# One edge tile in 15 of a graph network, gathered by GpSimd or copied by column on ScalarE and VectorE

### What is the reference?

```python
def _egnn_conv(x, src, dst, edge_attr, W_msg, W_edge, W_root, b):
    msg = x[src] @ W_msg + edge_attr @ W_edge
    agg = jax.ops.segment_max(msg, dst, num_segments=x.shape[0])
    agg = jnp.where(jnp.isneginf(agg), 0.0, agg)
    return agg + x @ W_root + b
...
def _L1_gnn_ref(x, ...):                      # third layer
    h = jax.nn.relu(edge_attr @ W1.T + b1)
    w = h @ W2.T + b2
    msg = w * x[src]
    agg = jax.ops.segment_sum(msg, dst, num_segments=x.shape[0])
    return jax.nn.relu(x @ Ws.T + bs + agg @ Wn.T + bn)
...
h = jnp.maximum(_layernorm(x), 0.0)
x = x + _L0_gnn_ref(h, ...)                   # two _egnn_conv, leaky relu after each
h = jnp.maximum(_layernorm(x), 0.0)
x = x + _L1_gnn_ref(h, ...)
```

### What was edited?

GpSimd no longer gathers the last tile of the last batch of a round (`POOL_TILES` is 5, 5, 4). The transposed features of all nodes stay in SBUF (`feat_all`, 96 rows and two of ones, 12,544 columns). For the 128 edges of that tile SyncE loads the source indices into one row, ScalarE and VectorE load them into registers, up to 32 at a time, and copy one column of `feat_all` per edge into `col_rows`, which has two sides used in turn. In the first two layers TensorE multiplies these columns by the message weights on top of the edge term; in the third it turns them, and VectorE copies the turned tile into the ring. ScalarE copies its columns in three pieces, one after each batch's other work; VectorE copies a piece after the first batch, one after the second, and one ahead of the third. The loops that have a side are unrolled by two rounds. ScalarE no longer makes masks or copies digits; VectorE reads `keep` and `digits` in place. The trip of the transposed features through device memory is gone.

```diff
+MAX_REGS = 32
+ACT_COLS = [[(0, 40), (40, 72), (72, 104)], [(0, 32), (32, 64), (64, 96)], [(0, 28), (28, 56), (56, 80)]]
+DVE_COLS = [[(104, 112), (112, 120), (120, 128)], [(96, 108), (108, 120), (120, 128)],
+            [(80, 96), (96, 112), (112, 128)]]
...
+COL_R, COL_C = RING - 1, SB - 1
+POOL_TILES = [SB - (r == COL_R) for r in range(RING)]
...
+        feat_cols = feat_all[:, :].rearrange("d (p t) -> d t p", t=NT)
...
+        def copy_columns(kind, copy, side, begin, end):
+            for first in range(begin, end, MAX_REGS):
+                stop = min(first + MAX_REGS, end)
+                _, cols = nc.values_load_multi_w_load_instructions(
+                    idx_row[0:1, first:stop], engines=[kind], min_val=0, max_val=N - 1,
+                    skip_runtime_bounds_check_because="src holds node numbers")
+                for lane, col in zip(range(first, stop), cols):
+                    last = copy(col_rows[:, side, lane:lane + 1], feat_all[0:D, bass.ds(col, 1)])
+            return last
...
@@ SyncE, edge phase, for r in range(RING)
-                            sp.wait_ge(gathered[k][r], (i + 1) * 16 * SB)
+                            sp.wait_ge(gathered[k][r], (i + 1) * 16 * POOL_TILES[r])
                             load_src(k, (i + 1) * RING + r, r)
+                            sp.wait_ge(act_copied[k], i * RING + r + 1)
+                            load_idx(i + 1, *ACT_COLS[k][r], act_idx_loaded[r])
+                            if r == RING - 1:
+                                sp.wait_ge(dve_copied[k], (i + 1) * RING)
+                                load_idx(i + 1, DVE_COLS[k][0][0], P, dve_idx_loaded)
...
@@ GpSimd, edge phase
-                        for c in range(SB):
+                        for c in range(POOL_TILES[r]):
                             pool.indirect_dma_start(
...
@@ TensorE, first two layers
+                        if r == COL_R:
+                            pe.wait_ge(act_copied[k], (i + 1) * RING)
+                            pe.wait_ge(dve_copied[k], (i + 1) * RING)
+                            last = nc.tensor.matmul(term[r][:, COL_C * D:COL_C * D + D], col_rows[:, side, :],
+                                                    MSG_W[k][:, :], start=False, stop=True)
...
@@ ScalarE, edge phase, for r in range(RING)
-                        copy = nc.scalar.activation(keep_ring[:, r, :], source, ACT.Identity,
-                                                    bias=far_below[:, 0:1], scale=FLT_MAX)
-                        if k == 0:
-                            copy = nc.scalar.copy(digit_ring[:, r, :, :], digits[:, :, bass.ds(b * SB, SB)])
...
+                        act.wait_ge(act_idx_loaded[r], (k * ITERS + i + 1) * 16)
+                        if not early:
+                            act.wait_ge(term_ready[k], (i - 2) * RING + COL_R + 1)
+                        copy_columns(mybir.EngineType.Activation, nc.scalar.copy, side, *ACT_COLS[k][r]
+                                     ).then_inc(act_copied[k], 1)
...
@@ VectorE, setup
+                v.memset(feat_all[D:D + 2, :], 1.0).then_inc(s_feat_ones, 1)
...
@@ VectorE, edge phase, for r in range(RING)
+                        if r == RING - 1:
+                            copy_lanes(i, r, side, early)
...
+                        if k == 2 and r == COL_R:
+                            v.tensor_copy(rows_ring[:, r, COL_C, :], turned_ps[:, 0:D]).then_inc(cols_kept, 1)
...
                             v.scalar_tensor_tensor(out=state_ring[:, r, c, :], in0=before_this,
-                                                   scalar=keep_ring[:, r, c:c + 1], in1=rows_ring[:, r, c, :],
+                                                   scalar=keep[:, bass.ds(b * SB + c, 1)], in1=row,
...
+                        if r < RING - 1:
+                            copy_lanes(i, r, side, early)
```

More of the change, by code:

```diff
@@ L65 @@
 FAR = float(1 << 20)
-assert NT % (NB * NRING) == 0 and NITERS > 3 and ITERS > 3
+assert NT % (NB * NRING) == 0 and NITERS > 3 and ITERS == HEAD + 2 * PAIRS + TAIL and HEAD % 2 == 1
 def gnn_program(nc, x, src, dst, ea32, ea17, w1_msg, w1_root, w1_edge, w2_msg, w2_root, w2_edge,
@@ L84, in gnn_program @@
         running = dram("running", [P * T + 1, D])
-        feat_dram = [dram(f"feat_dram{k}", [D, NPAD]) for k in range(3)]
         node_row_dram = dram("node_row_dram", [HI, P], I32)
@@ L119, in gnn_program @@
         hid_ring = sb("hid_ring", [D + 1, RING, SB * P])
+        idx_row = sb("idx_row", [1, P], I32)
+        col_rows = sb("col_rows", [D, 2, P])
         row_ring = sb("row_ring", [P, NRING, NB], I32)
@@ L167, in gnn_program @@
         tail_ps, shift_ps, whole_ps, before_ps = bank[3], bank[4], bank[5], bank[6]
+        turned_ps = bank[5]
         tr_ps = bank[0:2]
@@ L202, in gnn_program @@
         LAYERS = range(3)
-        src_loaded = [[sem(f"src_loaded_{k}_{r}") for r in range(RING)] for k in LAYERS]
-        attr_loaded = [[sem(f"attr_loaded_{k}_{r}") for r in range(RING)] for k in LAYERS]
+        src_loaded = [sem(f"src_loaded_{r}") for r in range(RING)]
+        attr_loaded = [sem(f"attr_loaded_{r}") for r in range(RING)]
         gathered = [[sem(f"gathered_{k}_{r}") for r in range(RING)] for k in LAYERS]
-        dumped = [[sem(f"dumped_{k}_{r}") for r in range(RING)] for k in LAYERS]
+        dumped = [sem(f"dumped_{r}") for r in range(RING)]
         gather_turn = sem("gather_turn")
-        keep_copied = [sem(f"keep_copied_{k}") for k in LAYERS]
         term_ready = [sem(f"term_ready_{k}") for k in LAYERS]
@@ L212, in gnn_program @@
         scanned = [sem(f"batch_scanned_{k}") for k in LAYERS]
+        act_idx_loaded = [sem(f"scalar_indices_loaded_{r}") for r in range(RING)]
+        dve_idx_loaded = sem("vector_indices_loaded")
+        cols_kept = sem("turned_columns_kept")
+        act_turn, dve_turn, idx_turn = sem("scalar_turn"), sem("vector_turn"), sem("index_turn")
+        act_copied = [sem(f"columns_copied_by_scalar_{k}") for k in LAYERS]
+        dve_copied = [sem(f"columns_copied_by_vector_{k}") for k in LAYERS]
         state_init = [sem(f"state_init_{k}") for k in LAYERS]
@@ L243, in gnn_program @@
         root_kept = sem("root_terms_kept")
-        feat_stored = {k: [sem(f"features_stored_{k}_{q}") for q in range(NRING)] for k in (0, 1, 2)}
-        prev_loaded = {k: [sem(f"features_loaded_{k}_{q}") for q in range(NRING)] for k in (1, 2, 3)}
+        s_feat_ones = sem("feature_ones_rows_ready")
         store_ready = [sem(f"store_rows_ready_{k}") for k in PHASES]
@@ L264, in edge_loop, with sided_loop @@
                 body(i, False)
+        def sided_loop(eng, body):
+            for i in range(HEAD):
+                body(i, i % 2, i == 0, i < 2, False)
+            with eng.Fori(0, PAIRS) as j:
+                body(j * 2 + HEAD, 1, False, False, False)
+                body(j * 2 + (HEAD + 1), 0, False, False, False)
+            for i in range(ITERS - TAIL, ITERS):
+                body(i, i % 2, False, False, i == ITERS - 1)
         def node_loop(eng, body):
@@ L269, in node_loop, with skewed_steps @@
                 body(i, False)
+        def skewed_steps(iters, ring, lead, follow, start=None):
+            steps = iters * ring
+            lead(0, 0, True)
+            for b in range(steps):
+                i, r = divmod(b, ring)
+                if start:
+                    start(i, r, i == 0)
+                if b + 1 < steps:
+                    lead((b + 1) // ring, (b + 1) % ring, b + 1 < ring)
+                follow(i, r, i == 0)
         def skewed_loop(eng, iters, ring, lead, follow, ahead=1, start=None):
@@ L292, in skewed_loop, with node_tile @@
                 body(i, False, iters - i)
-        def node_batch_t(i, q):
-            return bass.ds((i * NRING + q) * (NB * P), NB * P)
+        feat_cols = feat_all[:, :].rearrange("d (p t) -> d t p", t=NT)
+        def node_tile(rows, i, q, c, n=1):
+            return feat_cols[0:rows, bass.ds((i * NRING + q) * NB + c, n), :]
+        def copy_columns(kind, copy, side, begin, end):
[7 more added lines that the diff above has]
+            return last
         def node_cols(i, q):
@@ L356, in node_phase @@
                     sp.wait_ge(s_noderow_w, 16)
[L357 to L361, removed]
                 skewed_loop(sp, NITERS, NRING, loads, stores, ahead=NRING + 1)
             def load_src(k, b, r):
-                sp.dma_start(src_ring[:, r, :], src[:, bass.ds(b * SB, SB)]).then_inc(src_loaded[k][r], 16)
+                sp.dma_start(src_ring[:, r, :], src[:, bass.ds(b * SB, SB)]).then_inc(src_loaded[r], 16)
             def load_attr(k, b, r):
@@ L369, in load_attr, with load_idx @@
                 sp.dma_start(attr_ring[0:width, r, :], attr[:, bass.ds(b * (SB * P), SB * P)]
-                             ).then_inc(attr_loaded[k][r], 16)
+                             ).then_inc(attr_loaded[r], 16)
+            def load_idx(i, begin, end, loaded):
```

(91 more changed lines are left out.)

62 lines of the change are left out of this document (30 added, 32 removed).

### What does the profiler show before the change?

One profiled execution on the slowest core, in us unless ns is written; L12 is line 12 of the kernel. 1 busy time (PEld: TensorE's weight loads), 2 busy tenths in 40 slices (PEclk: granted clock), 3 DMA queues, 4 the chain that ended last, 5 costly groups with the idle time before them and its releaser, 6 DMA issues.

```text
span 12679.8 us, 138413 instructions
## 1 busy us (share of the span) xinstructions
PE 7050.6 (56%) x26735; PEld 5559.1 (44%) x26735; DVE 5478.1 (43%) x13727; ACT 1286.7 (10%) x4110; POOL 9474.2 (75%) x9984
## 2 busy tenths in 40 slices
PE   5545455454545533333333333347777777777777
PEld 4444444444444533333333333335555555555555
DVE  6555555555555333333333333343333333333332
ACT  1000000000000000000000000011111111111111
POOL 5777777777777677777777777767777777777777
PEclk5555555555555555555555555555555555555555
DMA  3333333333333333333333333333333333333333
GB/s 116 92 92 92 92 92 92 92 92 92 91 92 92 107 92 92 92 92 92 92 92 92 92 92 92 92 106 87 86 87 86 86 87 86 87 87 86 86 87 93
DMA packets 980877, 1162.54 MB, mean 92 GB/s; under 512 B 504974, under 2 KB 752752, under 8 KB 980602
## 3 DMA queue, kind: packets, MB, share of 16 engines
q0 software_dynamic: 319200, 490.93, 20.0%
q1 hardware_dynamic: 661546, 671.36, 15.8%
q10 hardware_dynamic: 112, 0.04, 0.0%
HBM read 651.86 MB, written 509.46 MB: 92 GB/s over the span
## 4 chain that ended last, share of the span: by engine, by line
POOL 43%; issue 35%; DMA 11%; DVE 10%; POOLq 1%; PE 0%; SPq 0%; DVEq 0%; ACT 0%; ACTq 0%
POOL rows_ring L441 41%; DMA rows_ring<-table,src_ring 10%; DVE state_ring L971 7%; DVE rows_ring L956 3%; POOL agg L476 2%; POOLq L263 0%; PE bank L531 0%; PE bank L506 0%; SPq L345 0%; DVEq L955 0%; DMA agg<-running,row_ring 0%; DMA fix_vals<-running,fix_row 0%; POOLq L439 0%; DMA running<-fix_vals,fix_row 0%; DVE act_t L850 0%
## 5 line engine op out<-in xcount | busy, mean ns | idle before, releaser
L441 POOL DMA_INDIRECT rows_ring<-table,src_ring x9675 | 9172.6, 948 | 3066.5 <-issue 2785.6
L586 PE MATMUL bank<-w_edge_sb,attr_ring 32*128 32x96 f32 x12900 | 3150.5, 427 | 2459.1 <-DMA attr_ring<-in_ea 2458.1
L956 DVE TENSOR_TENSOR rows_ring<-bank,rows_ring 128x480 f32<-128x480 f32 x1935 | 1272.8, 658 | 6392.4 <-DMA rows_ring<-table,src_ring 6392.4
L586 PEld LDWEIGHTS bank<-w_edge_sb,attr_ring 32*128 32x128 f32 x12900 | 2842.9, 324 | 2701.9 <-issue 2611.1
L971 DVE SCALAR_TENSOR_TENSOR state_ring<-state_ring,keep_ring,rows_ring 128x96 f32<-128x96 f32 x9675 | 3114.3, 322 | 445.3 <-DVE rows_ring L956 126.6
L604 PE MATMUL bank<-attr_ring,w_h_sb 18*96 18x512 f32 x1290 | 1297.4, 1107 | 928.8 <-DMA attr_ring<-in_ea 926.6
L594 PE MATMUL bank<-lo_hot,hi_hot 128*98 128x128 bf16 x3225 | 496.2, 318 | 2019.9 <-DVE hi_hot L950 2019.9
L617 PE MATMUL bank<-w_e_sb,hid_ring 97*128 97x96 f32 x6450 | 1579.1, 432 | 0.0
L617 PEld LDWEIGHTS bank<-w_e_sb,hid_ring 97*128 97x128 f32 x6450 | 1423.6, 328 | 178.8 <-issue 178.8
L594 PEld LDWEIGHTS bank<-lo_hot,hi_hot 128*98 128x98 bf16 x3225 | 360.1, 194 | 2175.5 <-DVE hi_hot L950 2175.5
L749 ACT ACTIVATE keep_ring<-keep_mul,far_below 128x5 f32 (+1 forms) x1290 | 385.5, 299 | 7624.8 <-DVE state_ring L971 7618.2
(11 more groups left out here) (100 smaller groups left out, 986.7 us busy)
## 6 DMA issues: line engine op xcount, KB each, us to landing
running<-state_ring SPq DMA_DIRECT2D x1935, 240.0 KB, 2.0
rows_ring<-table,src_ring POOLq DMA_INDIRECT x9675, 2.5
attr_ring<-in_ea SPq DMA_DIRECT2D x1290, 80.0 KB, 2.2
src_ring<-in_src SPq DMA_DIRECT2D x1935, 2.5 KB, 1.7
attr_ring<-in_ea SPq DMA_DIRECT2D x645, 45.0 KB
feat_dram<-feat_t SPq DMA_DIRECT2D x42, 336.0 KB, 3.4
prev_t<-feat_dram SPq DMA_DIRECT2D x42, 336.0 KB, 3.6
table<-store SPq DMA_DIRECT2D x28, 336.0 KB, 2.8
```

Source lines behind the costliest of these rows:

```text
L441: pool.indirect_dma_start(rows_ring[:, r, c, :], None, table[k][:, :], bass.IndirectOffsetOnAxis(ap=src_ring[:, r, c:c + 1], axis=0),).the ...
L586: last = nc.tensor.matmul(term[r][:, c * D:c * D + D], attr_ring[0:DE0, r, c * P:c * P + P], w[:, :], start=True, stop=True)
L956: v.tensor_tensor(flat(rows_ring[:, r]), term[r][:, 0:BD], flat(rows_ring[:, r]), join).then_inc(combined[k], 1)
```

### How fast was the old version?

| what | value |
|---|---|
| median of 3 runs | 12,684.46 us |
| profiled execution, its own time | 12,681.61 us |
| span of its profile | 12,679.8 us |
| GpSimd busy | 9474.2 us, 75% |
| TensorE matmul busy | 7050.6 us, 56% |
| VectorE busy | 5478.1 us, 43% |
| ScalarE busy | 1286.7 us, 10% |
| granted TensorE clock | 0.502 |
| DMA traffic | 92 GB/s over the span |

### Did it help?

Change in run time: +4.1%.

The kernel after takes 13,205.14 us, the median of four runs (13,204.56 to 13,208.09), beside 12,684.45 us for the kernel before: 1.0412 times as long, interval 1.0394 to 1.0430. It is slower; the forecast was 11,930 us. The profiled execution has a span of 13,206.6 us.

The account below looks back on a forecast made before the run. The prediction took GpSimd's gathers to bound all three edge layers: 12,684 - 797 for removed gathers + 10 for small terms = 11,897 us, plus 30 us for late columns, giving 11,930 us, range 11,840 to 12,500 us.

Parts of the forecast that it names:

- VectorE's share is small: VectorE's one-column copies in the rounds: each gives way after 0.07 us, so its 24, 32 or 48 columns cost little.
- the 17.3 us of 14 gathers: Edge layers: a round falls from 18.5 to 17.3 us if GpSimd stays the bound; ScalarE's columns must fit into it.
- 797 us over three layers: GpSimd in the edge layers: 645 gathers taken away, one per round of each layer, at 1.236 us each.
- ScalarE's price: ScalarE's column copies in a round: by 0.15 us each they take 15.6 us, with register loads unpriced.
- The rival to the forecast: ScalarE at 0.20 us a column plus about 2 us of loads becomes the bound, about 14,500 us; chance of slower 0.18.
- The memset of the two rows: Beside the loop: setting two rows of 12,544 columns costs about 11 us once.
- Keeping the features on chip: Node phases: features kept on chip save a few microseconds per phase.
- The 30 us added for late columns: Added to the sum of 11,897 us for rounds in which the copied columns come late.

### Why was the prediction wrong?

**Main cause.** The third layer took 4948 us instead of 4044, 904 us more, while the first two layers together took 381 us less. It grew because VectorE's 48 columns of a round and their register loads, 9.3 us, were put in line with its joins and scans of 9.3 us and with two waits for TensorE of 4.2 us together: a round of 23 us where 14 gathers need 17.5. VectorE, and no longer GpSimd, bounded that layer. With half of VectorE's columns left out of that layer the kernel took 12,268 us instead of 13,205; with half of ScalarE's left out it took 13,210.

**The step that failed: "VectorE's share is small".** The forecast kept GpSimd as the bound of all three layers and set VectorE aside with 0.07 us for a column, from one pair of one-column operations. The trace shows 16 columns in 1.88 us, 0.12 each, and a register load of 1.10 us for every 16, so with the gap around it 0.196 us a column. The 48 columns of the third layer cost 9.3 us instead of 3.4. The forecast did say that no row prices the register loads, but weighed that only against ScalarE.

**What it left out: who waits for whom.** The forecast compared ScalarE's sum with the 17.3 us of 14 gathers, and added up nothing for VectorE. Before the change VectorE's joins and scans took about 7.5 us of a round of 18.8; with 9.3 us for columns they would still have fitted (an estimate: no run has these two alone). The rest of the 23 us is 1.7 for the mask's address, told below, 0.3 for copying the turned tile, and 4.2 of waits. TensorE turns the columns ahead of the third batch's term, the turn needs all of VectorE's columns, VectorE's last piece stood right ahead of that batch, and so VectorE was idle while TensorE turned and multiplied. With the pieces moved ahead of the first batch (and one wait added at the start of each layer) the kernel took 12,833 us, and the third layer 520 us less. The change as it was described, with the last piece ahead of the third batch, held that dependency.

**Also unpriced: the mask's address.** The scan reads its mask at an address worked out from the loop's register, and its steps begin about 0.47 us apart instead of 0.355. With the address fixed the kernel took 12,971 us, 234 less, all of it in the third layer.

**The gathers were priced rightly.** 797 us over three layers is 266 us a layer; the second layer, where nothing else stands in the way, gave back 265.

**ScalarE's price came out close, by luck.** It copied 32 columns in 3.06 us, 0.096 each, and its loads of 32 registers take 1.96 us: together about 0.16 us a column. The forecast had 0.15 for the copy, half as much again as it takes, and nothing for the loads, 0.06 a column; the two errors nearly cancel. The rival to the forecast, by which ScalarE would take 0.20 us a column and bound every layer, at 14,500 us, did not happen: the kernel did get slower, but through VectorE. (That sum has a slip: its 23, 21 and 21 us are about 3.2 us over 18.5 on average, not 2.8, which would make some 14,700 us.) Each copy by itself lasts 187 ns. The Trainium skill's page "VectorE: DVE Perf Modes", section "The TRN2 errata", gives ScalarE 224 cycles and one per element at 1.2 GHz, by which one column would be estimated at 188 ns; the trace agrees for the length of one copy, but the copies overlap, and 187 ns is not the price of a column. In the first layer 104 columns with their loads make about 16.5 us, close to the 17.3; with half of them left out that layer fell by 79 us, so there ScalarE did cost something.

**The small terms.** The memset of the two rows took 10.5 us (11 forecast). Keeping the features on chip saved nothing on the whole: between the layers the stretch from one layer's stitch to the next layer's first gather fell by 2.9 and 4.5 us, as forecast, but the start and the end grew by 6.0 and 4.5 us, and the time outside the edge layers went from 538.7 to 541.8 us. The 30 us added for late columns were far too few.

**What stays open.** How near VectorE's own 18.6 us a round the third layer can come: with the pieces moved ahead it took 20.6, and with VectorE's indices also asked for earlier the wait moved to SyncE's queue, and the kernel took 12,857 us. Open too is the other part of what keeps the first layer at 18.3 us a round, above 17.5. Even the 18.6 us would leave the third layer where it was before, without its share of the 797 us.

### What carries over to other kernels?

Work moved to an engine that looks idle on average has to be priced in the stage where it runs, in the order in which that engine runs it: list what waits for its last piece, and what it waits for next, and add up that loop, not only its busy time. A copy addressed by a register costs the register's load too, and an address worked out in a loop can stand between two dependent steps. Where a later consumer needs pieces spread over a round, put them where the consumer's latency is covered by other work, and look at every in-order queue, the one that issues the loads too, that such a move makes wait.

### What did the hardware show that was not expected?

- A register load's time grows with its count: VectorE's 8, 12 and 16 registers took 0.60, 0.85 and 1.10 us, and ScalarE's 32 took 1.96 us, about 0.06 us a register. The Trainium skill's page "DMA: Bandwidth & Descriptors", section "Latency and other measured facts", gives a floor of about 600 ns for such a load; the shortest in the kernel after took 546 ns, for 8 registers, and the loads of 12 and more took 0.85 us and up.
- One-column copies on VectorE last 150 ns and start about 115 ns apart; on ScalarE they last 187 ns and start about 93 ns apart. So the engine whose single copy lasts longer copies more columns in the same time.
- TensorE's granted clock was 0.50 (1.2 GHz) in the kernel before and 1.00 (2.4 GHz) in the one after. Ahead of the first edges TensorE was busy much alike in both, 44 and 45 of the 50 us from 40 to 90 us; in the one before, the clock fell in that stretch. Windows of TensorE (us, busy (count), granted clock, DMA share, GB/s), before:

```profile
40.00:90.00 50.00, 44.20 (x209) 0.54 0.43 145
90.00:100.00 10.00, 3.21 (x16) 0.50 0.13 25
```

and after:

```profile
40.00:90.00 50.00, 45.21 (x189) 1.00 0.17 66
90.00:100.00 10.00, 5.12 (x22) 1.00 0.19 63
```

The edge product of the first two layers took 427 ns on average at the lower level and 423 at the higher. One run of the kernel before had a mean granted clock of 0.664 and took 12,692.69 us; the six runs beside it, at 0.502 or 0.503, took 12,690.99 to 12,693.03. So the clock explains nothing of the difference here.
